# A graph network on one Trainium2 core: the second convolution's split between gathered groups and bucketed groups, from 100 and 70 to 64 and 96

## The chip, the cores and the metric

The kernel runs on one NeuronCore of one Trainium2 chip. Its engines work side by side and meet at semaphores: TensorE (PE, matmuls and their weight loads), VectorE (DVE), ScalarE (ACT), GpSimd (POOL) and SyncE (SP), with 16 DMA engines between HBM and the on-chip memory. The metric is the device time of one execution in microseconds (us), lower is better; the time before is the median of three runs.

## The reference

A graph of 12,500 nodes with 32 features and 200,000 edges, sorted by destination. One layer of messages with a small radial network comes first (it is not touched here), then three graph convolutions. Cut to what matters:

```python
src, dst, norm = gcn_norm(edge_index, n)       # adds one loop edge per node

def gcn_conv(x, src, dst, norm, W, b, n_nodes):
    h = x @ W
    msg = h[src] * norm[:, None]
    out = segment_sum(msg, dst, num_segments=n_nodes)
    return out + b

h = relu(gcn_conv(x, src, dst, norm, W1, b1, n))   # 32 -> 128
h = relu(gcn_conv(h, src, dst, norm, W2, b2, n))   # 128 -> 128
h = relu(gcn_conv(h, src, dst, norm, W3, b3, n))   # 128 -> 32
```

The kernel sums before it multiplies by the weights where that is narrower: the first and third convolution sum rows of 32 features (held as three bf16 parts, 96 wide), the second sums rows of 128 features in fp32.

## The kernel before

**Two ways to sum edges.** Each convolution adds, for every edge, the source's row of a table into the destination's column of an accumulator (`accT`, in SBUF). The kernel does this in two ways, side by side, on two parts of the edge list.

A *gathered group* is 1024 edges. GpSimd fetches their source rows from the table in HBM by eight indirect DMAs of 128 rows (line 768, tile `rows`). ScalarE (in the second convolution) builds a one-hot of the destinations within a window of 80 nodes: eight distances (line 834) and one further operation (line 841). TensorE multiplies rows and one-hot in eight matmuls into the tile `sums` (line 2137, the *sum*), and VectorE adds the window to the accumulator (line 1750).

A *bucketed group* is 1408 edges. Its sources are sorted, by work done once during the first convolution, into 100 buckets by the 128-node block that they lie in; the table itself stands in SBUF (`table2`, in the arena). The group is worked off in five *chunks* of 20 blocks. For a chunk VectorE marks the sources (line 1597) and the destinations (line 1623), TensorE takes the rows from the table with 20 matmuls (line 2051, the *take*), ScalarE copies them out of PSUM (lines 987 and 988), and TensorE gives them to their destinations with five matmuls (line 2066, the *give*). After the last chunk of a bucket the second convolution turns the result by one transpose (line 2076, the *turn*; ScalarE's copy for it is line 999) and VectorE adds it (line 1710). The list of places of a bucket is loaded from HBM to all partitions by ScalarE's queue (line 952, `places_d`): at the end of bucket v, the list of bucket v + 2. In the second convolution all these matmuls are fp32.

**The split and the order.** Constants set the split. `GATHERED[n]` is how many groups of convolution n, from the front of the edge list, are gathered; the rest is bucketed. `LOOP[n]` holds gathered and bucketed groups of one iteration, `REST[n]` those of the last. The function `sweep` writes the first and the last iteration out and loops over those between. Within an iteration all engines walk through the chunks; `shape` spreads the groups over them:

```python
groups, buckets = REST[n] if last else LOOP[n]
return groups, buckets * NCK, [-(-u * buckets * NCK // groups) for u in range(groups)]
```

At a chunk in that list TensorE does, in this order, the take of the chunk, the group's sum, and the give of the chunk before; at other chunks the take and the give of the chunk before.

**Who waits for whom.** A take waits for its marks and, two chunks back, for the copies out of PSUM; a give waits for the copies of its chunk and for the destinations' marks. GpSimd's gathers of group u wait until the sum of group u - 4 has read the same buffer (four buffers of `rows`, filled four groups ahead). SyncE loads a group's indices (line 622) once the buffer's last gather has landed.

The second convolution before: eight iterations, seven of 12 gathered and 8 bucketed groups (40 chunks), the last of 16 and 14 (70 chunks); 100 gathered and 70 bucketed groups in all, 350 chunks.

Of the kernel before, what the change touches and what calls it, by code (L numbers as in the profile page):

```python
# [38 lines left out]
NG = -(-E // GE)  # L39
UNROLL = 4  # L40
# [23 lines left out]

GATHERED = [NG, 92, 100, 64]
LOOP = [(UNROLL, 0), (12, 10), (12, 8), (8, 12)]
REST = [(UNROLL, 0), (8, 6), (16, 14), (8, 12)]
ITS = [NIT] + [(GATHERED[n] - REST[n][0]) // LOOP[n][0] + 1 for n in (1, 2, 3)]  # L70
E0 = GATHERED[3] * GE
BJ = 11
BE = BJ * P
NBG = -(-(E - E0) // BE)
PLAST = (E - E0 - (NBG - 1) * BE) // BJ
BUCKETED = [0] + [NBG - (GATHERED[n] * GE - E0) // BE for n in (1, 2, 3)]
BWIN = 96
CWIN = 80

FILLED = [P] + [P - (GATHERED[n] * GE - E0) % BE // TPG for n in (1, 2, 3)]  # L80
CAP = 32
# [9 lines left out]
RANKS = 12  # L91
OWN = LOOP[1][1]
SLOTS = 2
# [7 lines left out]
for n in (1, 2, 3):  # L101
    assert (GATHERED[n] * GE - E0) % BE % (32 * TPG) == 0 and FILLED[n] > 0 and LOOP[n][0] * (ITS[n] - 1) + REST[n][0] == GATHERED[n]
    assert LOOP[n][1] % 2 == 0 and LOOP[n][1] * (ITS[n] - 1) + REST[n][1] == BUCKETED[n]
OTHERS = NBG - BUCKETED[1]
OWN_LAST = BUCKETED[1] - 2 - OWN * (ITS[1] - 1)
RANKS_LAST = OWN_LAST + OTHERS - (RANKS - OWN) * (ITS[1] - 1)
assert RANKS % SLOTS == 0 and 4 * RANKS + 2 <= LOOP[1][1] * NCK and OWN_LAST == REST[1][1] - 2
assert OWN_LAST <= RANKS_LAST and 3 * RANKS_LAST == REST[1][1] * NCK

# [23 lines left out]
def gnn_kernel(nc, x, src, dst, edge_attr, edge_weight, w1, b1, w2, b2,  # L133
               W1, B1, W2, B2, W3, B3, out):
    ctx = ExitStack()
    with ctx:
# [294 lines left out]
        class Step:  # L431


            def __init__(self, eng, it, n=0):
                self.eng, self.it, self.known = eng, it, {}
                self.nit, (self.groups, self.buckets) = ITS[n], LOOP[n]
                self.peeled = isinstance(it, int)
# [13 lines left out]
        def rounds_before(n):  # L451

            return sum(GATHERED[:n]) // UNROLL

# [81 lines left out]
        def shape(n, last):  # L536

            groups, buckets = REST[n] if last else LOOP[n]
            return groups, buckets * NCK, [-(-u * buckets * NCK // groups) for u in range(groups)]
# [1727 lines left out]
```

How the kernel before makes its waits and increments, by code:

```python
        @block.sync  # L581
        def _(sp):
            for h, lo, hi in ((0, 0, 96), (0, 96, NB), (1, 0, 96), (1, 96, NB - 1)):
                sp.dma_start(dst_rows[lo:hi, h, :],
                             dst[(h * NB + lo) * GE:(h * NB + hi) * GE].rearrange("(g e) -> g e", e=GE)).then_inc(rows_in, 16)
            for at, n in ((0, ETAIL), (ETAIL, HALF - ETAIL), (HALF, HALF)):
                sp.dma_start(dst_rows[NB - 1:NB, 1, at:at + n],
                             dst[E - n:E].rearrange("(g e) -> g e", g=1)).then_inc(rows_in, 16)
            sp.dma_start(xn[:, 0:NB - 1, :], x[0:NCOL, :].rearrange("(p b) f -> p b f", p=P)).then_inc(x_in, 16)
            sp.wait_ge(pads, 1)
            sp.dma_start(xn[0:N - NCOL, NB - 1, :], x[NCOL:N, :]).then_inc(x_in, 16)
            def groups_of(lo, hi):
                return edge_attr[lo * GE:hi * GE, :].rearrange("(g e) c -> g (e c)", e=GE)
            for h, lo, hi in ((0, 0, 96), (0, 96, NB), (1, 0, 96)):
                sp.dma_start(attr_rows[lo:hi, h, :], groups_of(h * NB + lo, h * NB + hi)).then_inc(edges_in, 16)
            sp.wait_ge(pads, 2)
            sp.dma_start(attr_rows[96:NB - 1, 1, :], groups_of(NB + 96, NG - 1)).then_inc(edges_in, 16)
            sp.dma_start(attr_rows[NB - 1:NB, 1, 0:3 * ETAIL],
                         edge_attr[(NG - 1) * GE:E, :].rearrange("(g e) c -> g (e c)", g=1)).then_inc(edges_in, 16)
            sp.wait_ge(made, 9)
            sp.wait_ge(meta_ready, 2)
```

## Time and profile before

| | us |
|---|---|
| median of 3 runs | 8066.38 (8041.97 to 8079.02) |
| span of the profiled execution | 8083.0 |
| layer of messages, first convolution and the table after it | 0 to 4824 |
| second convolution, takes to last turn | 4824 to 6839 |
| table, third convolution, output | 6839 to 8083 |

The profile is one execution on the chip. "Busy" is the time in which an engine executes; an engine's idle time is put down to what ended it: an instruction of another engine, a DMA, "remote" (a semaphore whose sender the profile doesn't place at that time), or "issue" (nothing that the profile shows). PEclk is the granted TensorE clock as a share of full speed; 0.5 and 1.0 are its two levels, 1.2 and 2.4 GHz. Every fp32 matmul leaves two records, so a take counts x40, a give x10 and a sum x16.

### The profile page before, as it was taken

The page shows a single profiled execution, that of the slowest core. Times are in us where ns is not written, and L with a number is a line of the kernel's source. Part 1 is how long each engine was busy: PE and PEld are TensorE (multiplying, and loading weights), DVE is VectorE, ACT ScalarE, POOL GpSimd, SP SyncE. Part 2 cuts the span into 40 slices and gives each one's busy share as a digit, 9 for nine tenths or more (in the row PEclk, how much of TensorE's full clock was granted, in tenths as well). Part 3 has the DMA queues.
Part 4 walks back from the last instruction along what each step waited for, and adds up shares of the span by engine and source line. Part 5 has one row for each costly group of instructions (what it writes and reads, how often), then busy time and mean ns, then how long its engine had stood idle before and what let it go on. Part 6 is the DMA issues. An engine that isn't in the chain of part 4 may idle for free.

```text
span 8083.0 us, 169450 instructions
## 1 busy us (share of the span) xinstructions
PE 5256.2 (65%) x62463; PEld 3511.6 (43%) x62464; DVE 3618.0 (45%) x8469; ACT 2730.5 (34%) x6550; POOL 3513.2 (43%) x3660
## 2 busy tenths in 40 slices
PE   4777677776767775554544557777777778455555
PEld 2444344443434443333333345555555556333333
DVE  6666566665656656444444442222222223333334
ACT  3333333333333333444444432222222223222222
POOL 5545445444444542444444434333333332444442
PEclk8877788787877776555555567887777788565566
DMA  2111111111111113222222221111111112222223
GB/s 66 26 26 27 24 26 27 26 26 24 27 24 26 26 25 37 59 55 55 55 55 55 55 80 55 57 56 53 56 55 53 55 55 83 68 79 81 78 82 87
DMA packets 494908, 400.37 MB, mean 50 GB/s; under 512 B 269575, under 2 KB 454828, under 8 KB 493537
## 3 DMA queue, kind: packets, MB, share of 16 engines
q10 hardware_dynamic: 146996, 207.67, 7.6%
q0 software_dynamic: 115712, 109.02, 7.1%
q1 hardware_dynamic: 231536, 74.48, 4.2%
q8 instruction: 459, 7.52, 0.4%
q14 instruction: 205, 1.68, 0.1%
HBM read 375.52 MB, written 15.29 MB: 48 GB/s over the span
## 4 chain that ended last, share of the span: by engine, by line
PE 38%; another core or an unknown queue 22%; DVE 18%; issue 17%; ACT 2%; DVEq 1%; DMA 1%; ACTq 0%; SPq 0%
PE radial L2051 14%; PE sums L1926 5%; DVE scratch L1344 4%; DVE scratch L1336 4%; PE sums L2137 4%; PE psX L2066 3%; PE psT L2066 3%; PE radial L1911 2%; PE psX L2069 2%; DVE scratch L1354 2%; PE psT L2069 1%; DVE shared L1310 1%; PE radial L2033 1%; PE radial L1908 1%
## 5 line engine op out<-in xcount | busy, mean ns | idle before, releaser
L768 POOL DMA_INDIRECT rows<-table,idx x3616 | 3486.8, 964 | 4415.6 <-PE sums L2137 2099.7
L2051 PE MATMUL radial<-arena,shared 128*32 128x96 bf16 (+1 forms) x31200 | 1469.7, 283 | 1072.6 <-issue 907.8
L2051 PEld LDWEIGHTS radial<-arena,shared 128*32 128x32 bf16 (+1 forms) x31200 | 848.1, 120 | 1551.6 <-issue 1311.4
L1926 PE MATMUL sums<-scratch,onehot 128*64 128x264 f32 (+1 forms) x9408 | 1134.5, 393 | 378.2 <-DVE scratch L1361 207.2
L1926 PEld LDWEIGHTS sums<-scratch,onehot 128*64 128x64 f32 x9408 | 818.2, 161 | 924.6 <-issue 480.7
L834 ACT ACTIVATE dist<-iota,rel 128x64 f32<-128x64 f32 (+1 forms) x2368 | 619.5, 342 | 1190.4 <-PE sums L1926 790.0
L1597 DVE TENSOR_SCALAR shared<-scratch,line 128x640 bf16<-128x640 bf16 (+1 forms) x906 | 408.3, 451 | 1367.9 <-remote 1102.7
L991 ACT CAST scratch<-radial 128x480 bf16<-128x480 f32 x860 | 470.8, 556 | 1593.4 <-remote 985.1
L1911 PE MATMUL radial<-shared 64*128 64x384 f32 x3136 | 880.9, 583 | 81.4 <-issue 77.8
L1336 DVE TENSOR_TENSOR scratch<-radial,shared 128x512 f32<-128x512 f32 x784 | 536.4, 684 | 740.4 <-remote 704.1
L1344 DVE TENSOR_TENSOR scratch<-radial,shared 128x768 f32<-128x768 f32 x784 | 741.6, 946 | 0.0
L987 ACT COPY scratch<-radial 128x384 f32<-128x384 f32 x350 | 167.3, 478 | 1275.4 <-remote 824.9
L1908 PE MATMUL radial<-shared 64*128 64x384 bf16 x1568 | 304.2, 370 | 403.2 <-DVE scratch L1344 239.6
L1626 DVE TENSOR_TENSOR shared<-radial,shared 128x480 bf16<-128x480 bf16 x860 | 345.0, 402 | 354.3 <-remote 231.3
L857 ACT ACTIVATE shared<-shared,b1c,w1c 128x512 f32<-128x512 f32 x196 | 256.9, 1311 | 657.1 <-remote 642.3
L1911 PEld LDWEIGHTS radial<-shared 64*128 64x128 f32 x3136 | 371.7, 222 | 206.1 <-issue 203.5
L1623 DVE TENSOR_TENSOR shared<-iota,shared 128x480 f32<-128x480 f32 x350 | 230.1, 657 | 394.9 <-remote 182.3
L2069 PE MATMUL psT<-shared,scratch 128*96 128x96 bf16 x2150 | 252.7, 271 | 203.0 <-issue 107.9
L2069 PE MATMUL psX<-shared,scratch 128*96 128x96 bf16 x2150 | 242.8, 264 | 187.3 <-issue 107.7
L1908 PEld LDWEIGHTS radial<-shared 64*128 64x128 bf16 x1568 | 81.9, 96 | 648.3 <-issue 321.1
L2137 PE MATMUL sums<-onehot,rows 128*128 128x80 f32 (+1 forms) x2844 | 346.5, 286 | 25.9 <-issue 24.9
L2137 PEld LDWEIGHTS sums<-onehot,rows 128*128 128x128 f32 (+1 forms) x2844 | 310.3, 196 | 77.3 <-issue 65.6
(236 smaller groups left out, 5445.4 us busy)
## 6 DMA issues: line engine op xcount, KB each, us to landing
scratch<-places_d ACTq DMA_DIRECT2D x242, 800.0 KB
rows<-table,idx POOLq DMA_INDIRECT x3616
shared<-in_edge_weight SPq DMA_DIRECT2D x390, 128.0 KB
idx<-in_src SPq DMA_DIRECT2D x451, 4.0 KB
table<-arena SPq DMA_DIRECT2D x24, 256.0 KB, 2.7
table<-arena SPq DMA_DIRECT2D x2, 1176.0 KB, 10.6
accT<-in_edge_attr SPq DMA_DIRECT2D x2, 1152.0 KB
table<-arena SPq DMA_DIRECT2D x24, 96.0 KB, 2.0
```

The costliest lines, as they stand in the source:

```text
L768: (pool.indirect_dma_start(rows_3[:, r, j, :] if n in (1, 3) else rows[:, r, j, 0:WIDTH[n]], None, tables[n], bass.IndirectOffsetOnAxis(ap ...
L834: ins = nc.scalar.activation(dist[:, j, 0:span], iota[:, 0:span], ACT.Abs, scale=-1.0, bias=rel[:, bass.ds(step.tile(u) + j, 1)])
L991: nc.scalar.copy(taken[n][:, h, :, :], radial[0][:, h, 0:KC * F3].rearrange("p (t f) -> p t f", f=F3)).then_inc(bucket_copied, 1)
L1336: prod = v.tensor_tensor(msg[:, h, t:t + 2, 0:2 * SEG0].rearrange("p t (m s) -> p t m s", s=16), R[:, :, 0:256].rearrange("p t (m s) -> p ...
L1344: last = v.tensor_tensor(msg[:, h, t:t + 2, SEG0 + 16 * (MUL + 1):TAIL0].rearrange("p t (n s) -> p t n s", s=16), R[:, :, 256:384].unsquee ...
L1908: nc.tensor.matmul(radial[q % 2][:, k, 0:RDIM], ones_h[half, :], bias_rows[half, :], start=True, stop=False, tile_position=(k * HID0, 0))
L1911: last = nc.tensor.matmul(radial[q % 2][:, k, 0:RDIM], hid[half, u % 2, q, :], w2n[half, 0, :], start=False, stop=True, tile_position=(k * ...
L1926: last = nc.tensor.matmul(there, onehot[:, u % 2, 4 * h + t, 0:SW], taken_from, start=(h + q + part == 0), stop=(h == 1 and q == 1 and par ...
L2051: last = nc.tensor.matmul(d, from_src[n][:, h, i, t, :], table_of(n, s), start=True, stop=True, tile_position=(0, 32 * i))
L2066: last = nc.tensor.matmul((psX if v % 2 else psT)[0:BWIN, 0:HID], to_dst[n][:, h, t, :], taken[n][:, h, t, :], start=(c + t == 0), stop=(c ...
L2069: last = nc.tensor.matmul((psX if v % 2 else psT)[0:w, 0:BWIN], taken[n][:, h, t, :], to_dst[n][:, h, t, :], start=(c + t == 0), stop=(c * ...
L2137: mm = nc.tensor.matmul(sums[0:w, u % 2, 0:CWIN], far_rows[j], (onehot if n == 2 else onehot_3)[0:counts[j], u % 2, j, 0:CWIN], start=(j = ...
```

## The change

The second convolution's constants are changed; it now has eight iterations, all of 8 gathered and 12 bucketed groups (60 chunks).

```diff
-GATHERED = [NG, 92, 100, 64]
-LOOP = [(UNROLL, 0), (12, 10), (12, 8), (8, 12)]
-REST = [(UNROLL, 0), (8, 6), (16, 14), (8, 12)]
+GATHERED = [NG, 92, 64, 64]
+LOOP = [(UNROLL, 0), (12, 10), (8, 12), (8, 12)]
+REST = [(UNROLL, 0), (8, 6), (8, 12), (8, 12)]
```

`ITS[2]` stays at 8, `BUCKETED[2]` goes from 70 to 96, the same as in the third convolution. The other constants, and with them the first and third convolution and the sorting of sources for all 96 bucketed groups, stay as they are. The last gathered group of the second convolution, cut to 96 partitions of destinations before, is whole now. Matmuls, marks, copies and gathers keep their forms; only how many there are and where they stand changes.

On TensorE, in the second convolution's first iteration, this stands from one sum to the next before the change (L2137 is the sum, L2051 a take, L2066 a give, L2076 a turn):

```order
L2137 MATMUL sums<-onehot,rows 128x80 x8
L2066 MATMUL psT<-scratch,shared 96x128 x5
L2051 MATMUL radial<-arena,shared 32x128 x20
L2066 MATMUL psT<-scratch,shared 96x128 x5
L2051 MATMUL radial<-arena,shared 32x128 x20
L2066 MATMUL psX<-scratch,shared 96x128 x5
L2076 MATMUL psT<-ident,scratch 128x96
L2051 MATMUL radial<-arena,shared 32x128 x20
```

At the same place after the change, the first twelve rows from a sum on:

```order
L2137 MATMUL sums<-onehot,rows 128x80 x8
L2066 MATMUL psX<-scratch,shared 96x128 x5
L2051 MATMUL radial<-arena,shared 32x128 x20
L2066 MATMUL psX<-scratch,shared 96x128 x5
L2051 MATMUL radial<-arena,shared 32x128 x20
L2066 MATMUL psX<-scratch,shared 96x128 x5
L2051 MATMUL radial<-arena,shared 32x128 x20
L2066 MATMUL psT<-scratch,shared 96x128 x5
L2076 MATMUL psX<-ident,scratch 128x96
L2051 MATMUL radial<-arena,shared 32x128 x20
L2066 MATMUL psT<-scratch,shared 96x128 x5
L2051 MATMUL radial<-arena,shared 32x128 x20
```

Two more pairs of give and take follow before the next sum: seven or eight chunks lie between two sums now, where three or four did (four or five in the last iteration).

On GpSimd, the indirect DMAs that fetch rows in the first iteration of the second convolution (128x128; the row ahead, 128x96, is the end of the first convolution):

```order
 L544 COMPARE_AND_BRANCH
 L768 DMA rows<-table,idx 128x96 x64
-L768 DMA rows<-table,idx 128x128 x96
+L768 DMA rows<-table,idx 128x128 x64
 L544 UNCONDITIONAL_BRANCH
 L544 ISA
```

Twelve groups of eight DMAs became eight groups of eight; the looped iterations change in the same way, and the last goes from 16 groups to 8.

## Rows read from the trace of the kernel before

**Rows 1.** Stretches: length, busy PE, PEld, DVE, ACT, POOL (count), PEclk, DMA share, GB/s.

```profile
4824.00:6840.00 2016.00, 1570.73 (x19170) 1173.86 (x19170) 453.70 (x869) 557.87 (x1668) 747.62 (x768) 0.80 0.19 55
...
6778.00:6840.00 62.00, 59.39 (x1006) 51.13 (x1005) 23.61 (x45) 24.56 (x71) 0.70 (x1) 0.96 0.11 32
```

**Rows 2.** Waits in that stretch: who waited for whom, total us, times, longest.

```profile
POOL rows L768 <- PE sums L2137: 995.9, 96, 14.7
ACT scratch L987 <- remote: 824.9, 101, 14.1
...
PE radial L2051 <- issue: 420.5, 659, 2.7
```

**Rows 3.** Timeline around one group's gathers: start, us, engine, line, operation.

```profile
5206.65 0.97 POOL L768 DMA_INDIRECT rows<-table,idx  x1 [11.58 <-PE sums L2137]
...
5206.92 1.30 PE L2051 MATMUL radial<-arena,shared 128*32 128x128 f32 x40
...
5209.42 0.46 PE L2051 MATMUL radial<-arena,shared 128*32 128x128 f32 x6
...
5215.29 0.48 ACT L987 COPY scratch<-radial 128x384 f32<-128x384 f32 x1 [9.51 <-remote]
...
5215.42 1.24 POOL L768 DMA_INDIRECT rows<-table,idx  x1 [0.30 <-issue]
...
5219.14 2.45 PE L2066 MATMUL psX<-scratch,shared 128*96 128x128 f32 x10
```

**Rows 4.** TensorE in short stretches: length, busy, granted clock, DMA share, GB/s.

```profile
5219.00:5221.00 2.00, 2.00 (x11) 0.50 0.07 2
...
5225.00:5227.00 2.00, 2.00 (x25) 1.00 0.03 8
...
6813.00:6823.00 10.00, 10.00 (x191) 1.00 0.01 3
```

**Rows 5.** TensorE's timeline at the end of the second convolution.

```profile
6799.24 2.01 PE L2137 MATMUL sums<-onehot,rows 128*128 128x80 f32 x16
...
6813.57 2.01 PE L2137 MATMUL sums<-onehot,rows 128*128 128x80 f32 x16
6815.41 1.27 PE L2066 MATMUL psT<-scratch,shared 128*96 128x128 f32 x10
...
6838.67 0.30 PE L2076 MATMUL psX<-ident,scratch 96*128 96x96 f32 x1 [0.35 <-ACT scratch L999]
```

**Rows 6.** VectorE's timeline: first destination marks of iterations 0 and 7; two sums' additions.

```profile
4824.30 0.65 DVE L1623 TENSOR_TENSOR shared<-iota,shared 128x480 f32<-128x480 f32 x1
4829.03 0.24 DVE L1750 TENSOR_TENSOR accT<-accT,sums 128x80 f32 x1 [4.08 <-PE sums L2137]
...
6520.19 0.66 DVE L1623 TENSOR_TENSOR shared<-iota,shared 128x480 f32<-128x480 f32 x1 [1.82 <-PE psX L2066]
...
6523.69 0.24 DVE L1750 TENSOR_TENSOR accT<-accT,sums 128x80 f32 x1 [2.83 <-PE sums L2137]
```

**Rows 7.** Groups of instructions in the stretch: count, busy us, mean ns, idle before.

```profile
L1623 DVE TENSOR_TENSOR shared<-iota,shared 128x480 f32<-128x480 f32 x350 | 230.1, 657 | 394.9 <-remote 182.3 <-PE psX L2066 110.0 <-PE psT L2066 102.6
...
L834 ACT ACTIVATE dist<-iota,rel 128x80 f32<-128x80 f32 x798 | 223.2, 356 | 24.2 <-issue 23.7
...
L1597 DVE TENSOR_SCALAR shared<-scratch,line 128x640 f32<-128x640 bf16 x349 | 194.0, 556 | 799.0 <-remote 694.6 <-PE radial L2051 95.2 <-issue 8.5
L987 ACT COPY scratch<-radial 128x384 f32<-128x384 f32 x350 | 167.3, 478 | 1275.4 <-remote 824.9 <-PE radial L2051 449.4
L988 ACT COPY scratch<-radial 128x256 f32<-128x256 f32 x350 | 132.3, 378 | 0.0
L841 ACT ACTIVATE onehot<-dist,one 128x640 f32<-128x640 f32 x100 | 83.7, 836 | 0.0
```

**Rows 8.** DMA from 6783 to 6838 us: the instruction queue, and issues by line.

```profile
q8 instruction: 9, 0.15, 1.2%
...
scratch<-places_d ACTq DMA_DIRECT2D x2, 800.0 KB
```

## The prediction

> **What bounds the kernel now.** The change touches only the second convolution, so I read that stretch alone: from its first source matmuls at 4824 us to its last one at about 6839 us, some 2016 us of the span [rows 1]. I read busy times first, then waits, then one group's timeline, then the end of the stretch, where nothing is gathered any more.
>
> TensorE is the busiest engine there, 1571 of 2016 us, VectorE and ScalarE stand at 454 and 558 [rows 1]. GpSimd is not the bound: before each of the 96 groups gathered inside the stretch it waits for TensorE's sum, 995.9 us in all [rows 2]. But TensorE's idle time in the take line is "issue", 420.5 us: it waits for nothing that the profile names [rows 2]. The timeline shows when. GpSimd begins a group's eight gathers at 5206.65 and ends the last at 5216.66 us. TensorE runs on normally for 2.8 us, then one take of a chunk, which needs 1.30 us elsewhere, lasts from 5209.42 to 5219.14 us, some instructions at a time. ScalarE, which needs the take before that one, is released 7 us late, at 5215.29 [rows 3]. When the gathers stop, TensorE runs again, at first at the lower of its two clock levels: granted 0.50, then 1.00 some 6 us later [rows 4]. Over the stretch ScalarE's copy waits 101 times for such a late release, 824.9 us [rows 2]; that is one for nearly every one of the 96 groups, against 70 buckets.
>
> The end of the stretch is the control. The last four groups were gathered long before, and GpSimd's last gather ends at 6779 us. There TensorE is busy 59.4 of 62 us [rows 1]: between the sums at 6799.24 and 6813.57 lie five chunks, one turn and one sum, 14.33 us. A sum takes 1.84 us (6813.57 to 6815.41), so **a chunk costs 2.50 us** with its share of the turn [rows 5]. The clock stays at 1.00 [rows 4]. So I read the second convolution as TensorE's own work plus one stall per gathered group.
>
> **The price of a gathered group.** Seven iterations of 40 chunks and 12 groups reach from the first destination mark at 4824.30 to the one at 6520.19 us [rows 6]: 1695.9 / 7 = 242.3 us. Less 40 x 2.50 = 100 for the chunks, 142.3 us are left for 12 groups, 11.86 us each: 1.84 for the sum, 10.0 for the stall. The last iteration has 70 chunks, 12 groups with gathers behind them and 4 without. By these prices it takes 175 + 142.3 + 4 x 1.84 = 324.7 us; the trace has 6520.19 to the last turn's end at 6838.97 [rows 5, 6], 318.8. That iteration alone gives (318.8 - 175 - 7.4) / 12 = 11.37 us per group. I take the middle, **11.6 us**. The iterations' shapes differ (14 buckets to 16 groups against 8 to 12), so a stall that went with buckets would not fit both: the last iteration would be overcharged if it paid by bucket.
>
> **The change part by part.** Per program the second convolution goes from 350 chunks and 100 groups to 480 and 64. In both, four groups are gathered before its start and the last four have no gather behind them; so 96 stalls become 60.
>
> Added: 26 buckets = 130 chunks of 20 takes and 5 gives, all on TensorE, the path: 130 x 2.50 = +325 us. Removed: 36 groups of eight sums with their gathers: 36 x 11.6 = -418 us, of which the sums are 66 and the stalls 352. **Sum: -93 us.**
>
> Beside the path: VectorE gets 130 x (0.556 + 0.657) = 158 us more marks, ScalarE 130 x (0.478 + 0.378) = 111 us more copies and 36 x (8 x 0.356 + 0.836) = 133 us fewer one-hots [rows 7]. Both stay under a third of the stretch. The proof that they keep pace is the end of the stretch, where every chunk has these same marks and copies and TensorE does not wait; if that cover went, each added chunk would have to come out 0.7 us longer (93 / 130) to eat the gain. 26 more place lists of 800 KB are loaded on ScalarE's queue: two of them fall into the gapless end [rows 8], so I cost them at nothing; each is asked for a whole bucket before it is needed, at least 12.5 us (5 x 2.50). SyncE issues 36 index loads fewer, and GpSimd's waits change nothing: they already end with the sum of four groups earlier. The third convolution does the same work as before.
>
> Bounds of the two prices. If the group costs only the last iteration's 11.37 us: 325 - 409 = -84. If instead I take the chunk's price from within the gathered part, where 28 intervals between sums with four chunks last 21.69 us on average and 56 with three 19.42 (of these 84 intervals the first begins and the last ends with the additions in [rows 6]), a chunk is worth 2.27 us and a group (242.3 - 90.8) / 12 = 12.62: 295 - 454 = -159. Since an interval's length depends on where the turn falls, I trust the gapless rows more; -84 to -159 is the range of sizes.
>
> A rule speaks against this reading. The rows show TensorE held while GpSimd gathers [rows 3]. The Trainium skill, page "SBUF — State Buffer", section "Who interferes with whom", says that only VectorE and GpSimd share ports, and: "PE and ACT never wait on anyone." By it a gather would cost TensorE nothing, and the sum would be that of the first rival. The row does not agree with it as far as a held TensorE goes; whether ports are involved at all, no row shows.
>
> The profiled execution spans 8083 us, 17 above the median of 8066.38; I take the difference over to the median: 8066 - 93 = **7973 us**.
>
> **The rivals.** First, slower: the stall belongs to TensorE's own instruction stream, and only happens to fall beside the gathers. Then it grows with the stream: matmuls go from 350 x 25 + 100 x 8 + 70 = 9620 to 480 x 25 + 64 x 8 + 96 = 12608. Stalls of 96 x 9.76 = 937 us become 1228 (+291), and the work itself grows by 325 - 36 x 1.84 = +259: together +550, **8616 us**. It decides as soon as the gathers own less than 259 / 36 = 7.2 of the 9.8 us. For it: the wait is called "issue". Against it: 55 us at the end with 9 loads on the instruction queue [rows 8] and TensorE busy throughout [rows 1]. The Trainium skill, page "Runtime: NRT & Kernel Launch", section "Instruction fetch mechanics", says that instructions arrive in blocks of 16 KiB, 256 of them, by a queue of their own; by that rule a stall would follow the count of blocks. The end of the stretch does not agree. Chance 4%.
>
> Second, slower: longer dense runs bring the granted clock down. A chunk at the lower level takes twice 2.50 us; 93 / 2.5 = 37 of the 480 chunks more at that level decide. If all 130 added ones ran so: -93 + 325 = +232, **8298 us**. For it: the mean granted clock in the stretch is 0.80 [rows 1]. Against it: what precedes each fall is the stall, not work, and the gapless end is granted 1.00 [rows 4]. Chance 4%.
>
> Third, no change: a chunk in the long runs costs 3.2 us, since copy, mark and give no longer fit under the take and give beside them. It gives about **8066 us**. Against it stands the same gapless end. Chance 6%.
>
> **How the numbers follow.** Forecast 7973, chance 86%, no change 6%, slower 8%. The prices alone give 7907 to 7982. I set the low end at 7915, since the -159 rests on the weaker rows, and the high end at 8025, half-way to no change, for stalls that shrink less than their number and for the spread of the runs (8042 to 8079). That leaves out the two slower rivals, no change and the edges, 2 in 10. A measurement of this kernel can tell about 0.5%, 40 us, from no change: faster 0.86, same 0.06, slower 0.08.
>
> **What would show it.** In the changed kernel the stretch should be about 1923 us long; GpSimd should gather 60 groups in it; ScalarE's late releases should fall from 101 to about 65; intervals between sums should be near 30 us for seven or eight chunks (7.5 x 2.50 + 11.6), and after the last gather some 29 chunks should run without a gap at a granted clock of 1.00. The forecast is wrong if gaps appear in chunks with no gather beside them, if the interval is above 32 us, or if the granted clock of the stretch falls below 0.80.

## The result

The changed kernel takes 8012.48 us (median of 7 runs, 7998.22 to 8022.01), the kernel before, run beside it, 8064.02 (7 runs, 8041.97 to 8097.68). The ratio is 0.9933 with an interval of 0.9912 to 0.9954: faster, by 52 us where 93 were forecast. The direction held, and the time lies in the range; the size of the gain was 41 us too large.

Of the profiled executions, before spans 8083.0 and after 7996.0 us, 87 less. Three parts make this up. The second convolution went from 4824.30 to 6838.97 [rows 5, 6], 2014.7 us, and goes now from its first destination mark at 4795.36 to the end of its last turn at 6748.35, 1953.0 us: **-61.7**. What follows takes 1247.6 instead of 1244.0 us (+4). The rest, -29, lies ahead of the second convolution, in code that wasn't changed; over all kernels of this study with the same code there, the second convolution starts between 4759 and 4824 us. So the changed stretch is to be explained, not the span. It came to 1953 where the forecast had 1923.

The stretch after, in the columns of [rows 1], and below it the end, after the last gather:

```profile
4795.00:6749.00 1954.00, 1651.62 (x25120) 1306.98 (x25120) 611.36 (x1118) 564.24 (x1630) 460.19 (x480) 0.86 0.19 58
...
6688.00:6749.00 61.00, 60.00 (x1119) 52.42 (x1117) 26.35 (x48) 21.74 (x62) 0.00 (x0) 1.00 0.13 44
```

TensorE is busier (1652 of 1954 us where it was 1571 of 2016), its granted clock is 0.86 where it was 0.80, GpSimd gathers 480 / 8 = 60 groups, and the end is as gapless as in [rows 1]. The waits of the stretch, as in [rows 2]:

```profile
POOL rows L768 <- PE sums L2137: 1262.9, 60, 28.3
...
ACT scratch L987 <- remote: 475.0, 61, 9.5
...
PE radial L2051 <- issue: 284.5, 424, 2.9
```

ScalarE's late releases went from 101 to 61, as the stalls did. All this is as forecast. What is not stands at five places of TensorE's timeline, of which this is one (start, us, engine, line, operation; idle time before it and what ended it):

```profile
5256.20 2.01 PE L2137 MATMUL sums<-onehot,rows 128*128 128x80 f32 x16
...
5282.17 1.33 PE L2066 MATMUL psX<-scratch,shared 128*96 128x128 f32 x10
5285.81 0.62 PE L2051 MATMUL radial<-arena,shared 128*32 128x128 f32 x11 [2.30 <-issue]
5289.10 1.93 PE L2051 MATMUL radial<-arena,shared 128*32 128x128 f32 x29 [2.67 <-issue]
5290.95 3.70 PE L2137 MATMUL sums<-onehot,rows 128*128 128x80 f32 x16
5294.45 2.37 PE L2066 MATMUL psX<-scratch,shared 128*96 128x128 f32 x10
```

Here TensorE jumps back to the head of the loop. It stands still 2.30 us, does 11 of the 40 records of a take, stands still 2.67 us more, and then works at the lower level: the sum lasts 3.70 us instead of 2.01, the give 2.37 instead of 1.33. In the columns of [rows 1], the granted clock is 0.50 in the 7 us behind the second pause:

```profile
5289.00:5296.00 7.00, 6.90 (x53) 6.41 (x54) 0.70 (x2) 0.75 (x2) 0.58 (x1) 0.50 0.01 2
```

GpSimd isn't gathering:

```profile
5267.86 0.94 POOL L768 DMA_INDIRECT rows<-table,idx  x1 [0.30 <-issue]
...
5295.42 1.07 POOL L768 DMA_INDIRECT rows<-table,idx  x1 [26.62 <-PE sums L2137]
```

Its last gather ended almost 15 us before the first pause, and the next group's begins after the sum. So this is a gap of another kind than that of [rows 3]. The interval between the two sums' additions on VectorE, 36.5 us, is the longest up to there; intervals at the same place of an iteration without a jump last 28.9 and 29.6 us.

```profile
5258.43 0.24 DVE L1750 TENSOR_TENSOR accT<-accT,sums 128x80 f32 x1 [2.61 <-PE sums L2137]
...
5294.98 0.24 DVE L1750 TENSOR_TENSOR accT<-accT,sums 128x80 f32 x1 [9.76 <-PE sums L2137]
```

Eight iterations, of which the first and the last are written out, jump back five times; the five intervals are 36.5, 36.5, 38.2, 37.6 and 36.2 us.

With the forecast's 2.50 us for a chunk and 1.84 for a sum, what is left of an interval is its stall. Over the 55 intervals after with gathers and without a jump it is 9.9 us on average, over the five with a jump 17.7. Five times 7.8 is 39 us.

The kernel before jumps back five times too. One of these places:

```profile
5299.25 2.45 PE L2066 MATMUL psX<-scratch,shared 128*96 128x128 f32 x10
5302.88 1.30 PE L2051 MATMUL radial<-arena,shared 128*32 128x128 f32 x40 [1.18 <-issue]
5304.42 2.01 PE L2137 MATMUL sums<-onehot,rows 128*128 128x80 f32 x16 [0.25 <-issue]
```

One pause of 1.18 us and no second, and the clock stays up. The five jumps before are not alike, though. At one of them GpSimd gathers from 7.1 us ahead of the pause to 4.1 us behind its start, and there are two pauses and the lower level:

```profile
5538.59 1.37 PE L2051 MATMUL radial<-arena,shared 128*32 128x128 f32 x37 [2.65 <-issue]
5541.10 0.65 PE L2051 MATMUL radial<-arena,shared 128*32 128x128 f32 x3 [1.13 <-issue]
5542.15 3.70 PE L2137 MATMUL sums<-onehot,rows 128*128 128x80 f32 x16 [0.41 <-issue]
```

Yet its interval, 18.0 us, is the shortest of the five (the others last 21.0 to 22.4). On average the five have a stall of 11.6 us, 1.6 over the 10.0 of the loop's others. So the jumps cost some 8 us before and 39 after. Nothing in the change says so: the number of jumps is the same.

### The profile page after: what moved, and what is told of

The parts are those of the page before. It is cut to its first block, busy times and chain, and to the rows that moved or that the text cites. A ratio compares the mean times of both kernels' runs of the same rounds, so it can differ in the third digit from the quotient of the medians.

```text
span 7996.0 us, 181959 instructions
## 1 busy us (share of the span) xinstructions
PE 5331.7 (67%) x68413; PEld 3640.8 (46%) x68414; DVE 3775.0 (47%) x8719; ACT 2740.0 (34%) x6512; POOL 3238.0 (40%) x3372
## 4 chain that ended last, share of the span: by engine, by line
PE 40%; another core or an unknown queue 21%; DVE 19%; issue 16%; ACT 2%; DVEq 2%; ACTq 0%; DMA 0%; SPq 0%; POOL 0%
PE radial L2051 14%; PE sums L1926 5%; DVE scratch L1344 4%; DVE scratch L1336 4%; PE psT L2066 4%; PE psX L2066 4%; PE sums L2137 3%; PE radial L1911 2%; PE psT L2069 2%; PE psX L2069 2%; DVE scratch L1354 2%; PE radial L2033 1%; DVE shared L1310 1%; PE radial L1908 1%
## 5 line engine op out<-in xcount | busy, mean ns | idle before, releaser
L768 POOL DMA_INDIRECT rows<-table,idx x3328 | 3211.5, 965 | 4563.5 <-PE sums L2137 2364.8
L2051 PE MATMUL radial<-arena,shared 128*32 128x128 f32 (+1 forms) x36400 | 1507.0, 277 | 913.5 <-issue 761.2
L2051 PEld LDWEIGHTS radial<-arena,shared 128*32 128x32 f32 (+1 forms) x36400 | 939.2, 117 | 1322.6 <-issue 1073.5
L1597 DVE TENSOR_SCALAR shared<-scratch,line 128x640 bf16<-128x640 bf16 (+1 forms) x1036 | 477.9, 461 | 1179.3 <-remote 824.2
L834 ACT ACTIVATE dist<-iota,rel 128x64 f32<-128x64 f32 (+1 forms) x2080 | 539.2, 340 | 1167.7 <-PE sums L1926 783.3
L987 ACT COPY scratch<-radial 128x384 f32<-128x384 f32 x480 | 230.2, 480 | 1210.4 <-PE radial L2051 735.2
L1623 DVE TENSOR_TENSOR shared<-iota,shared 128x480 f32<-128x480 f32 x480 | 316.1, 659 | 500.4 <-PE psX L2066 174.7
L2069 PE MATMUL psT<-shared,scratch 128*96 128x96 bf16 x2150 | 254.3, 272 | 207.1 <-issue 113.1
L2069 PE MATMUL psX<-shared,scratch 128*96 128x96 bf16 x2150 | 243.6, 265 | 208.1 <-issue 123.1
L2066 PE MATMUL psX<-scratch,shared 128*96 128x128 f32 x2400 | 357.2, 301 | 0.1
L2066 PE MATMUL psT<-scratch,shared 128*96 128x128 f32 x2400 | 351.9, 297 | 2.2 <-issue 1.8
```

Of the source, the lines that this page charges most:

```text
L768: (pool.indirect_dma_start(rows_3[:, r, j, :] if n in (1, 3) else rows[:, r, j, 0:WIDTH[n]], None, tables[n], bass.IndirectOffsetOnAxis(ap ...
L834: ins = nc.scalar.activation(dist[:, j, 0:span], iota[:, 0:span], ACT.Abs, scale=-1.0, bias=rel[:, bass.ds(step.tile(u) + j, 1)])
L1597: v.tensor_scalar(from_src[n][:, k % 2, :, :, :], places[v_ % 2][:, :, c * KC * CAP:(c + 1) * KC * CAP].rearrange("p i (t r) -> p i t r", ...
L2051: last = nc.tensor.matmul(d, from_src[n][:, h, i, t, :], table_of(n, s), start=True, stop=True, tile_position=(0, 32 * i))
L2066: last = nc.tensor.matmul((psX if v % 2 else psT)[0:BWIN, 0:HID], to_dst[n][:, h, t, :], taken[n][:, h, t, :], start=(c + t == 0), stop=(c ...
L2069: last = nc.tensor.matmul((psX if v % 2 else psT)[0:w, 0:BWIN], taken[n][:, h, t, :], to_dst[n][:, h, t, :], start=(c + t == 0), stop=(c * ...
```

## Experiments

Two theories were to be told apart first: that the missing gain lies in the jumps back (so many, at so much each), and that it lies in the gathers or in TensorE's instruction stream as a whole. All kernels start from the changed one unless something else is said.

**Fewer and more jumps.** Two kernels have the same 64 and 96 groups in other portions: five iterations, of which three are looped (two jumps), and sixteen, of which fourteen are looped (thirteen jumps).

```diff
-LOOP = [(UNROLL, 0), (12, 10), (8, 12), (8, 12)]
-REST = [(UNROLL, 0), (8, 6), (8, 12), (8, 12)]
+LOOP = [(UNROLL, 0), (12, 10), (12, 18), (8, 12)]
+REST = [(UNROLL, 0), (8, 6), (16, 24), (8, 12)]
```

The second one has (4, 6) in both places.

> The changed kernel's 64 gathered and 96 bucketed groups, in five iterations (four of 12 and 18, one of 16 and 24) where it has eight; the loop jumps back 2 times instead of 5, everything else is as in the changed kernel. Theory: in the changed kernel the five intervals between sums that hold a jump back of the loop last 36.2 to 38.2 us, the two at the same place of the first and the last iteration 29.6 and 28.9; so a jump costs 7.7 us on TensorE, five of them the 38 us that the forecast lacked. Three jumps fewer: -23 us against the changed kernel, some 7989 us. Rival: the long intervals are what a chunk costs in a long run, and the jump only falls among them: no difference, 8012 us.

> The same split in sixteen iterations of 4 and 6: 13 jumps back instead of 5, in a loop body half as long. Theory: each jump costs 7.7 us wherever no gather runs beside it: +62 us against the changed kernel, some 8074 us. Rival 1: chunks in long runs are dearer and the jump is free: 8012 us. Rival 2: the jump costs only where the body is long (a body of 30 chunks may still be at hand when the loop returns to its head): 5 jumps of 7.7 us fall away, -38 us, some 7974 us.

Five iterations: 7994.56 us, 0.9913 (0.9893 to 0.9934) of the kernel before; stretch 1928.8 us. The two intervals with jumps are 35.5 and 35.4 us, the same place of the first and the last iteration 30.4 and 29.8: some 5.3 us a jump. Sixteen: 8061.05 us, 1.0001 (0.9980 to 1.0023), the whole gain gone; all thirteen intervals with jumps last 36.6 to 37.9 us, and from first to last mark the stretch is 2011.8 us where the changed kernel has 1948.8. That is 63 us for eight more jumps, 7.9 each, the price read above. At one jump of each kernel, first five iterations:

```profile
5525.94 1.30 PE L2051 MATMUL radial<-arena,shared 128*32 128x128 f32 x40 [3.40 <-issue]
5527.49 3.69 PE L2137 MATMUL sums<-onehot,rows 128*128 128x80 f32 x16 [0.26 <-issue]
```

Then sixteen:

```profile
5025.92 0.97 PE L2051 MATMUL radial<-arena,shared 128*32 128x128 f32 x23 [3.07 <-issue]
5029.13 1.23 PE L2051 MATMUL radial<-arena,shared 128*32 128x128 f32 x17 [2.24 <-issue]
```

The same jump has one pause in the one and two in the other, and the second comes after 23 records where it came after 11 in the changed kernel. So jumps are paid by the piece, but a jump has no fixed price.

**Gathers beside the jump.** In the changed kernel a jump falls right ahead of a sum, when the gathers of the group before are done. If the sums stand at chunks 0, 8, 16 and so on, gathers should run during the last chunks before the jump and could cover it.

```diff
-return groups, buckets * NCK, [-(-u * buckets * NCK // groups) for u in range(groups)]
+return groups, buckets * NCK, [8 * u if n == 2 else -(-u * buckets * NCK // groups) for u in range(groups)]
```

> The changed kernel with the eight sums of an iteration at chunks 0, 8, 16, .. 56 instead of 0, 8, 15, 23, 30, 38, 45, 53: the last group's gathers now run while the loop jumps back. Theory: TensorE is held by the gathers at that time anyway, as it was in the kernel before (there the last sum stood three chunks ahead of the jump), so the jump's cost hides under the stall: -38 us at most against the changed kernel, 7975 to 7990 us, and no interval stands out. Rival: the jump is not what makes these intervals long: 8012 us, since the count of chunks, sums and gathers is the same.

7991.41 us, 0.9917 (0.9899 to 0.9936). The gain on the changed kernel is small (from first to last mark 1943.7 us against 1948.8), and not the one I had in mind: the intervals with jumps, now of four chunks, are 29.3 to 29.6 us where four chunks without a jump take 21.6. The jump costs 7.9 us as before. But the edit did not do what it was meant to: the last group's gathers end 8.1 to 9.1 us before the pause, here at 5286.83 us. So this run says nothing of a jump beside gathers. The one such jump on record is that of the kernel before, shown above. Its interval of 18.0 us lasts 18.1 where the same kernel has no loop (below), so there the jump added nothing; one case makes no rule. The second pause is there again, after 11 records:

```profile
5285.88 0.95 POOL L768 DMA_INDIRECT rows<-table,idx  x1 [0.30 <-issue]
...
5297.47 0.62 PE L2051 MATMUL radial<-arena,shared 128*32 128x128 f32 x11 [1.65 <-issue]
5300.65 1.45 PE L2051 MATMUL radial<-arena,shared 128*32 128x128 f32 x29 [2.56 <-issue]
5302.03 3.71 PE L2137 MATMUL sums<-onehot,rows 128*128 128x80 f32 x16
```

**No gathers.** In this kernel the second convolution's gathers are left out: GpSimd signals the rows by a small fill of its own, and the source rows of the gathered groups are missing from the sums. TensorE's instructions stay (L2153 is the sum here). The heart of the edit; the semaphores that SyncE and TensorE wait for are changed to match:

```diff
+if n == 2:
+    filled = rows[:, r, :, :] if first and use == 0 else stand_in[:, r:r + 1]
+    nc.gpsimd.memset(filled, 0.5).then_inc(rows_copied[r], 1)
+    continue
```

> The changed kernel without the gathers of the second convolution: GpSimd fills the four row buffers once with a constant, and from then on only says that a group is there, by one tiny instruction in place of eight indirect DMAs. The source rows of the second convolution's gathered groups are left out, all of TensorE's, VectorE's and ScalarE's work stays. Theory: the stall after each sum is GpSimd's gathering; 60 stalls of about 10 us vanish, an interval of 7.5 chunks falls from 30.6 to 20.6 us (7.5 x 2.50 + 1.84), and the time by some 590 us, to about 7420 us. Rival: the stall belongs to TensorE's own instruction stream and falls beside the gathers by chance: intervals stay near 30 us, 8012 us.

7395.79 us, 0.9175 (0.9148 to 0.9203). The stretch, as in [rows 1], and what TensorE does between two sums:

```profile
4759.00:6126.00 1367.00, 1341.05 (x25120) 1171.59 (x25120) 610.91 (x1118) 562.61 (x1630) 5.95 (x60) 0.98 0.19 60
```

```profile
5007.87 1.98 PE L2153 MATMUL sums<-onehot,rows 128*128 128x80 f32 x16 [0.27 <-issue]
...
5029.73 2.01 PE L2153 MATMUL sums<-onehot,rows 128*128 128x80 f32 x16
```

The 25120 matmul records and 480 chunks are the same as after, and TensorE is busy 1341 of 1367 us at a clock of 0.98. Eight chunks and a sum take 21.86 us: 8 x 2.50 + 1.84 = 21.84. The stretch is 586 us shorter than after; that is 60 x 9.77. Of these 9.8 us TensorE is idle for 4.6 only (302 us of idle time after, 26 here). In the other 5.2 the same records keep it busy longer (1651 us after, 1341 here): a few at a time during the gathers, and at the lower level behind them, as [rows 3] shows. So more than half of what was called a stall is slow work. Only the jumps are left, 26.6 to 27.1 us where the place has 19.3 otherwise: 7.5 us each, with no gather anywhere. So in the changed kernel there are two causes, and the jumps cost as much without the gathers.

**Plain DMAs.** The same number of DMAs of the same size, from the same engine and queue, but of consecutive rows: no list of indices. The sums are thus of other rows.

```diff
+if n == 2:
+    pool.dma_start(rows[:, r, j, 0:WIDTH[n]], tables[n][j * P:(j + 1) * P, :]).then_inc(gathered[r], 16)
+    continue
```

> The changed kernel with the second convolution's gathers as plain DMAs from GpSimd: 128 neighbouring rows of the table each, in place of rows by a list; which rows a gathered group sums is thereby other than the reference's. Eight DMAs of 64 KB to a group as before. Theory A: whatever GpSimd generates holds TensorE while it does; stalls stay at about the length of GpSimd's work per group. Theory B: only fetching rows by a list does it: stalls vanish, intervals of 7.5 chunks fall to 20.6 us, the time to about 7400 us as without gathers.

7410.37 us, 0.9181 (0.9142 to 0.9220), with a stretch of 1367 us: as if there were no transfers. The stretch, then GpSimd and then TensorE (L2054 is the take, L2069 the give) at one group:

```profile
4795.00:6162.00 1367.00, 1340.45 (x25115) 1171.28 (x25104) 612.20 (x1117) 561.88 (x1628) 259.52 (x489) 0.98 0.26 83
```

```profile
5200.69 4.21 POOL L769 DMA_DIRECT2D rows<-table  x8 [17.68 <-PE sums L2140]
```

```profile
5201.18 1.30 PE L2054 MATMUL radial<-arena,shared 128*32 128x128 f32 x40
5202.41 1.33 PE L2069 MATMUL psT<-scratch,shared 128*96 128x128 f32 x10
5203.67 1.30 PE L2054 MATMUL radial<-arena,shared 128*32 128x128 f32 x40
```

GpSimd issues eight DMAs in 4.2 us, and TensorE's takes beside them last 1.30 us and follow without a gap. More bytes a second flow than after (83 GB/s against 58). So neither the traffic nor a busy GpSimd queue holds TensorE; the fetch by a list does. Whether it is GpSimd's work on the list or the scattered rows themselves, these runs don't tell.

**The changed kernel once more**, beside the next ones.

> The changed kernel itself once more, so that the runs beside it are compared on one chip. Both theories: about 8012 us, 0.993 of the kernel before.

8024.2 us, 0.9936 (0.9918 to 0.9954), stretch 1958.2, intervals with jumps 36.0 to 37.9 us.

**The second convolution written out.** All eight iterations stand in the program one behind the other; the work and its order stay, the jumps go.

```diff
+if n == 2:
+    for it in range(ITS[n]):
+        body(Step(eng, it, n), it == 0, it == ITS[n] - 1)
+    return
```

> The changed kernel with all eight iterations of the second convolution written out, on every engine, so that nothing jumps back. Order, split and work are the same. Theory: each of the five jumps costs 6 to 8 us (pauses of TensorE behind the jump, and the lower clock after them): -38 us against the changed kernel, some 7974 us, and the longest of the intervals between sums falls from 38 to below 33 us. Rival: the pauses come with TensorE reaching new instructions, however it comes there, and a written-out program has more of those: pauses elsewhere, 8012 us or more.

> The changed kernel with the second convolution written out once more, on the chip of the two others: 0.9875 of the kernel before, some 7968 us.

7967.74 us, 0.9875 (0.9848 to 0.9903), and on another chip 7956.49, 0.9883 (0.9854 to 0.9911); stretches of 1915.1 and 1920.4 us, against 1953.0 and 1958.2 of the changed kernel's two. No interval is above 32.4 us in the first of them, and the mean stall is 9.91. The place where a loop's end was (L2055 is the take here, L2070 the give, L2141 the sum):

```profile
5499.37 1.30 PE L2055 MATMUL radial<-arena,shared 128*32 128x128 f32 x40
5500.60 1.33 PE L2070 MATMUL psX<-scratch,shared 128*96 128x128 f32 x10
5501.87 1.30 PE L2055 MATMUL radial<-arena,shared 128*32 128x128 f32 x40
5503.15 1.98 PE L2141 MATMUL sums<-onehot,rows 128*128 128x80 f32 x16
```

No pause, and no lower clock. The stretch is within 8 us of the forecast's (1923). Whether for the forecast's reasons, the same edit of the kernel before tells, further below.

**The loop head moved.** TensorE does 32 transposes, whose result nobody reads, once ahead of the second convolution. They only shift where its loop lies among TensorE's instructions.

```diff
+for _ in range(32):
+    nc.tensor.transpose(psX[:, 256:256 + P], ident[:, :], ident[:, :])
```

> The changed kernel with 32 idle transposes ahead of the second convolution on TensorE, which move the loop's head by so many instructions and cost some 4 us once. In the changed kernel TensorE pauses twice at each jump: ahead of the first take, 2.3 us, and again after 11 of its 40 records, 2.7 us; with the body of 30 chunks again after 23 records, with 90 chunks not again, and in the kernel before one pause of 1.2 us at most jumps. Theory: the second pause comes where the instructions behind the loop's head are not there yet, and that depends on where the head lies: moved by 32 transposes there is one pause, or the second stands elsewhere than after 11 records; with one pause -3 to -5 us for each of five jumps, less 4 us: some 7995 us. Rival: the pauses belong to the jump and the length of the body alone: two pauses, the second after 11 records again, 8016 us.

7994.93 us, 0.9909 (0.9883 to 0.9935); stretch 1935.7, 17 and 22 us less than the two without them, for added work. A jump:

```profile
5306.98 1.30 PE L2051 MATMUL radial<-arena,shared 128*32 128x128 f32 x40 [1.88 <-DVE shared L1597]
5308.60 2.01 PE L2137 MATMUL sums<-onehot,rows 128*128 128x80 f32 x16 [0.33 <-issue]
```

The second pause is gone at all five jumps, and the intervals with jumps are 32.5 to 33.3 us instead of 36 to 38; a jump now adds 3.5 us. The pause that is left is put down to VectorE's mark, which itself comes late at the jump. The clock stays up here and at one more jump. At the other three the sum still lasts 3.60 to 3.70 us, as here:

```profile
5551.49 1.66 PE L2051 MATMUL radial<-arena,shared 128*32 128x128 f32 x40 [2.05 <-DVE shared L1597]
5553.10 3.70 PE L2137 MATMUL sums<-onehot,rows 128*128 128x80 f32 x16
```

So the price of a jump hangs on where the loop lies, which an edit ahead of it or in it moves. The changed split moved it too. That this alone made five jumps cost 39 us where they cost 8 is not shown: in the kernel before the gathers also end 5.7 us or less ahead of the pause, or run beside it (14.5 to 16.3 us ahead after), and the give ahead of the jump is slow (2.45 us at the one shown).

**The split without a loop.** The kernel before, its second convolution written out by the same edit.

> The kernel before, 100 and 70, with the second convolution's eight iterations written out: the five jumps fall away there too. In its trace TensorE pauses about 1.2 us at most of its jumps, and the intervals with a jump last 20.9 us on average against 19.3 us at the same place of the first and last iteration. Theory: its jumps were cheap, 5 x 1.6 = 8 us: 0.999 of the kernel before, some 8066 us; the whole of what the forecast lacked is the dearer jump of the changed kernel, and written out, the split alone is worth the forecast: about 95 us between this kernel and the changed one written out. Rival: jumps cost the kernel before as much as the changed one (its gathers only blur them): -35 us, 0.9955, and the split alone is worth some 65 us.

8000.1 us, 0.9926 (0.9898 to 0.9954) of the looped kernel before; stretch 1962.9, 52 us less. Beside it on the same chip the changed kernel, written out, took 7956.49: the split alone is then worth 44 us, in the stretch 42 to 48. I had expected some 95, and that fell. Written out, the kernel before loses more than its 8 us of jumps. Its mean stall is 9.37 us instead of 9.91; most of this lies in 19 groups of the once looped iterations that begin at the third chunk of a bucket, which stall 8.08 us instead of 10.14. One of these:

```profile
5157.89 0.47 PE L2055 MATMUL radial<-arena,shared 128*32 128x128 f32 x6
5158.68 0.44 PE L2055 MATMUL radial<-arena,shared 128*32 128x128 f32 x6 [0.32 <-issue]
...
5166.86 1.33 PE L2055 MATMUL radial<-arena,shared 128*32 128x128 f32 x40 [0.77 <-issue]
```

While GpSimd gathers, TensorE gets four to six records about every 0.75 us, and afterwards runs at the full level at once, where [rows 3] shows a give of 2.45 us at this point. With these stalls the terms give +325 - (96 x 11.21 - 60 x 11.75) = -46 us, which is what was measured. As the stalls are read from these same traces, this is bookkeeping and no test.

**All three convolutions written out, and shifted.** The same edit with `n > 0`; then the 32 transposes on top of it, to see whether a shift also changes the stalls at gathers.

> The changed kernel with the iterations of all three convolutions written out; the first has eight iterations and five or six jumps, the third eight and five. Theory: a jump that costs TensorE 2 to 7 us where it is the bound costs less where it waits for other engines in any case: between 0 and -40 us against the kernel with the second convolution written out (0.9875 of the kernel before), some 7950 us. Rival: jumps cost nothing there, 7968 us.

> All three convolutions of the changed kernel written out, with the 32 idle transposes on TensorE ahead of the second one (some 4 us). In the kernel before, written out, the stall beside the gathers of one group in three fell from 10.1 to 8.1 us, and TensorE got on about twice as fast within it; written out, the changed kernel's stalls stayed at 9.9. Theory A: how fast TensorE gets on beside a gather depends on where its instructions lie in the program; moved by 32 transposes, the mean stall leaves 9.9 us by over 0.5 us, up or down (60 groups: 30 us or more of the stretch). Theory B: it does not; mean stall 9.9 us as in the same kernel without the transposes, the time within 10 us of it, 0.977 to 0.978 of the kernel before.

7880.37 us, 0.9772 (0.9746 to 0.9799): of all kernels here the fastest, some 180 us below the kernel before and 130 below the changed one. Its second convolution takes 1914.3 us, and what follows 1213.8 instead of 1247.6. The theory allowed at most 40 us against the kernel with the second convolution alone written out. Beside that one on the same chip (7956.49) it is 76 us by the medians, and 36 between the two profiled executions; which jumps these are was not read.

```profile
4776.00:6691.00 1915.00, 1626.33 (x25120) 1290.45 (x25120) 614.58 (x1119) 561.73 (x1631) 463.86 (x480) 0.87 0.19 59
```

Shifted: 7887.76 us, 0.9796 (0.9758 to 0.9835), no difference; the mean stall is 9.81 us, single ones 8.1 to 10.9. A shift moves the price of a jump, but of stalls at gathers in this split it changes nothing. Why those 19 groups stall less in the written-out kernel before stays open.

## Why the prediction was right, and where not

**What bounds the kernel.** Right: TensorE's own work and one stall per gathered group. Without the gathers TensorE is busy 1341 of 1367 us, and the stretch shrinks by 60 x 9.77 us. More than half of that is slow work and not idle time, which the forecast had inside its stall without telling it apart.

**The price of a chunk.** Right: 2.50 us. Between sums without gathers eight chunks take 20.02 us of 21.86. That copies, marks and gives would come out (the third rival, 3.2 us) is refuted by the same line, and by the gapless end.

**The price of a group.** Right for these two kernels: 11.6 us forecast, 11.73 after (1.84 + 9.89) and 11.66 before, both over the intervals without a jump. The two terms of the sum become +325 and 60 x 11.73 - 96 x 11.66 = -416 us: -91, against -93.

**The missing term.** The sum had no term for the jump back. It is 39 us after and 8 before: -91 + 31 = -60, and the trace has -61.7. The step that failed is "the price of a gathered group", where the boundaries between iterations were spread over the groups and so taken to go with them, although the list of what the change moves showed that the loop's body had become another one on TensorE. The trace before gave no size for this (1.18 us at a jump), but it showed the kind: a pause put down to "issue" at the head of the loop. Looking at each loop boundary apart would have added a term with bounds; its size could not be read from the kernel before, where the five jumps add 8 us together and a second pause stands only at the one with gathers beside it.

**What was luck.** That the prices add up so well holds for these two programs only. A group's price was taken to go with its gathers, whatever else moves. With the loop taken out of both kernels a group costs 11.21 us before and still 11.75 after, and the split alone is worth 42 to 48 us of the stretch, not 91. So the forecast counted on equal stalls, which the two looped kernels happen to have (9.8 and 9.9 us); why the written-out kernel before has shorter ones stays open.

**The rivals.** The first, that the stall belongs to TensorE's instruction stream, is refuted for the stalls at gathers (they vanish with the gathers, at the same stream, and in plain DMAs), and yet the missing term is of its kind. The second, a falling clock, is refuted: 0.86 after, 0.98 without gathers; at the jump shown it falls at 5286.5 us, in the second pause and not in dense work. Of the forecast's own alarms two went off, gaps with no gather beside them and intervals above 32 us, and both point at the jumps: only five intervals are above 33 us, all with a jump. Fourteen without one, all of eight chunks, last 32.2 to 32.6, so that alarm was set too near.

**The rule on who interferes.** The Trainium skill, page "SBUF — State Buffer", section "Who interferes with whom", says "PE and ACT never wait on anyone." As a rule on ports no run here speaks against it; as a reason to count gathers at nothing it would have been wrong by 586 us.

**What a jump waits for.** The trace has the loads of the instruction queue (q8 in [rows 8], 16 KB each), and they fit the pauses. Two of them start between 5282 and 5290 us in the changed kernel:

```profile
q8 instruction: 2, 0.03, 2.1%
```

The first runs from 5282.80 to 5284.14 us, and the first pause ends at 5285.81; the second from 5286.21 to 5287.60, and the second pause ends at 5289.10. At all 50 jumps of the nine looped traces the first pause ends 1.6 to 2.0 us after such a load has landed. In the six with a second pause after 11 or 23 records (the changed kernel twice, sixteen iterations, late sums, no gathers, plain DMAs) it ends 1.2 to 1.6 us after the next load. With the loop head moved the next load (5307.94 to 5309.00) has landed before TensorE gets that far, and there is no second pause. By these times TensorE waits at a jump for its instructions. The trace doesn't say which engine a load is for; that those of 16 KB are TensorE's goes by their number, 224 in the stretch after and 177 before, one to some 230 records of its matmuls and weight loads. In four of the five jumps before, the load starts some 1.8 us ahead of the pause, under a slow give (2.35 to 2.45 us), and in the changed kernel 0.2 to 0.7: the first pause before is shorter by about as much.

The Trainium skill, "Runtime: NRT & Kernel Launch", section "Instruction fetch mechanics", says that a taken branch whose target isn't in the window of instructions at hand forces a fetch before execution goes on, and that kernels therefore prefer to be written out. The runs agree: in the looped traces a pause of 0.9 to 3.4 us stands at each jump, and with the changed kernel written out TensorE does not pause at these places.

## What to carry to other kernels

Price a moved piece of work by its unit in a stretch where nothing else disturbs it, as here the chunk at the gapless end; that price held (20.02 us for eight). A stall's price is less safe: it held here, and not with the loop written out. Then look at each loop boundary on the bound engine by itself: an edit of a loop's body changes what a jump costs, here from 1.6 to 7.8 us, with the number of jumps unchanged. Where a loop has few iterations, write it out and time it: with all three convolutions that gave another 1.6% on top of the changed split, more than the split itself.

## What the hardware showed that I had not expected

- Eight fetches by list from GpSimd, 10 us of its time, cost TensorE 9.8 us: 4.6 of standing still and 5.2 of slower work. Eight plain DMAs of the same size from the same engine cost it nothing. In the second convolution that is 586 of 1953 us.
- A jump back on TensorE costs 1.6 to 7.9 us on average over a kernel's jumps, in one pause or two; in the changed kernel each pause ends 1.3 to 1.8 us after a load of 16 KB on the instruction queue has landed. Behind the two pauses of the changed kernel the granted clock is 0.50 for 7 us (3.70 instead of 2.01 us for a sum, 2.37 instead of 1.33 for a give). 32 idle transposes ahead of the loop took the second pause away.
- A stall beside a fetch by list has no fixed price either: in the same 19 groups 10.1 us in the looped kernel before and 8.1 written out; in the one of these looked at, TensorE got its instructions in even portions.
